# Cross attention sums from turned blocks of value columns, and an output that is stored in lots

**Profile.** One profiled execution on the slowest core, in us unless ns is written; L12 is line 12 of the kernel. 1 busy time (PEld: TensorE's weight loads), 2 busy tenths in 40 slices (PEclk: granted clock), 3 DMA queues, 4 the chain that ended last, 5 costly groups with the idle time before them and its releaser, 6 DMA issues. The chain is left out here.

```text
span 7434.9 us, 201698 instructions
## 1 busy us (share of the span) xinstructions
PE 6230.4 (84%) x70112; PEld 4529.6 (61%) x70113; DVE 5200.7 (70%) x11279; ACT 3757.2 (51%) x7739; POOL 2815.2 (38%) x4787
## 2 busy tenths in 40 slices
PE   6879999988458898888889888888988888699483
PEld 5768999854225566666656666666666665588341
DVE  6965666552337888888888888888888887443564
ACT  2323333312136666666667666666666666354121
POOL 2310000030325555555555555555555555000403
PEclk9988888889768999999999999999999999787597
DMA  1000000012300000000000000000000000000323
GB/s 32 0 18 5 4 4 4 10 62 75 95 14 14 15 12 15 15 15 12 15 15 15 12 15 15 14 14 15 15 12 15 15 15 7 13 10 6 113 63 95
DMA packets 136087, 172.77 MB, mean 23 GB/s; under 512 B 29104, under 2 KB 110096, under 8 KB 135184
## 3 DMA queue, kind: packets, MB, share of 16 engines
q1 hardware_dynamic: 122896, 135.34, 6.0%
q0 software_dynamic: 13056, 35.67, 1.5%
HBM read 128.74 MB, written 42.21 MB: 23 GB/s over the span
## 5 line engine op out<-in xcount | busy, mean ns | idle before, releaser
L2419 DVE TENSOR_TENSOR d_kq<-d_qkv,d_pre 128x512 f32<-128x512 f32 x768 | 527.3, 687 | 150.6 <-issue 146.9
L2384 DVE SCALAR_TENSOR_TENSOR d_y<-d_ps_kv,d_head,d_y 128x504 f32<-128x504 f32 (+2 forms) x768 | 561.5, 731 | 56.7 <-ACT d_y L2599 38.4
L1502 POOL MEMSET m_earlier<- 128x64 f32 x2 | 0.3, 152 | 1565.8 <-POOLq L2992 1565.8
L2758 PE MATMUL d_ps_kv<-d_xnT,d_wqkv 128*128 (+1 forms) x1024 | 552.3, 665 | 23.2 <-DVE d_y L2384 11.8
L2836 PE MATMUL d_ps_tx<-d_W,d_NT 64*64 64x64 f32 x10240 | 466.8, 234 | 100.9 <-DVE d_W L2467 98.7
L2836 PEld LDWEIGHTS d_ps_tx<-d_W,d_NT 64*64 64x64 f32 x10240 | 379.2, 143 | 261.8 <-issue 255.2
L2823 PE MATMUL d_ps_level<-d_kq,d_ks 128*64 128x64 f32 x10240 | 493.9, 246 | 1.2 <-ACT d_vT L2563 0.7
L2262 POOL TENSOR_TENSOR d_roots<-d_radicand,d_power 128x20 f32<-128x20 f32 x128 | 459.4, 3589 | 10.0
L2823 PEld LDWEIGHTS d_ps_level<-d_kq,d_ks 128*64 128x64 f32 x10240 | 399.2, 154 | 63.5 <-issue 14.9
L2591 ACT COPY d_T<-d_ps_tx 128x128 f32<-128x128 f32 x640 | 172.3, 269 | 514.1 <-PE d_ps_tx L2836 505.0
L2848 PE MATMUL d_ps_tx<-d_T,d_W 64*64 64x64 f32 x8192 | 373.6, 234 | 59.8 <-ACT d_T L2591 59.8
(11 more groups left out here) (461 smaller groups left out, 17210.7 us busy)
## 6 DMA issues: line engine op xcount, KB each, us to landing
d_wqkv<-in_d_wqkv SPq DMA_DIRECT2D x128, 384.0 KB, 3.1
m_xg<-m_rows_in SPq DMA_DIRECT2D x144, 128.0 KB, 2.0
m_rows_out<-m_ye SPq DMA_DIRECT2D x144, 128.0 KB, 1.7
b_ctx<-in_ctx SPq DMA_DIRECT2D x64, 128.0 KB, 2.0
d_wg<-in_d_wg SPq DMA_DIRECT2D x128, 64.0 KB, 2.6
x_sb<-in_x SPq DMA_DIRECT2D x8, 512.0 KB, 7.5
m_wgu<-in_m_wgu SPq DMA_DIRECT2D x2, 2048.0 KB
out<-x_sb SPq DMA_DIRECT2D x8, 512.0 KB
```

Source lines behind the costliest of these rows:

```text
L2384: ins = nc.vector.scalar_tensor_tensor(out3, in3, head[A.i][:, tap:tap + 1], out3, ALU.mult, ALU.add)
L2419: nc.vector.tensor_tensor(dst, src, by, ALU.mult).then_inc(sems["kq_ready"], 1)
L2758: last = nc.tensor.matmul(ps_qkv[j], wqkv[u.i][:, j, kt, :], xnT[:, kt, tokens(u)], start=(kt == 0), stop=(kt == KT - 1))
```

**Old kernel.**

- median of 3 runs: 7435.34 us (7430.4 to 7435.43)
- profiled execution: 7436.66 us, its span 7434.9 us
- mean granted TensorE clock: 0.877 of full speed
- busy share of the span: PE 84%, PEld 61%, DVE 70%, ACT 51%, POOL 38%
- stages that the change touches: layer 0's cross attention some 420 to 1481 us, layer 1's some 6384 to 6873 us, tail 7330 to 7435 us

**Computes.**

```python
def _L0_xattn_ref(hidden_states, attention_mask, adapter, Wq, Wk, Wv, Wo, gate):   # 32 heads of 8
    ...                      # q, k, v of hidden_states; q and k are rotated
    scores = jnp.einsum('bhqd,bhkd->bhqk', q, k) * inv_sqrt_d
    scores = scores + attention_mask
    ...
    w = jax.nn.softmax(scores.astype(jnp.float32), axis=-1).astype(q.dtype)
    attn_output = jnp.einsum('bhqk,bhkd->bhqd', w, v)
    ...                      # a_k, a_v of the adapter (the context), same Wk and Wv
    a_scores = jnp.einsum('bhqd,bhkd->bhqk', q, a_k) * inv_sqrt_d
    a_scores = jnp.tanh(gate) * jax.nn.softmax(a_scores.astype(jnp.float32), axis=-1).astype(q.dtype)
    attn_output = attn_output + jnp.einsum('bhqk,bhkd->bhqd', a_scores, a_v)
    ...
    return attn_output @ Wo

def _L1_xattn_ref(x, context, Wq, Wk, Wv):                                         # 32 heads of 8
    ...                      # q of x, k and v of context
    q = _rmsnorm(q)
    k = _rmsnorm(k)
    scores = jnp.einsum('bhnd,bhmd->bhnm', q, k) * scale
    attn = jax.nn.softmax(scores, axis=-1)
    out = jnp.einsum('bhnm,bhmd->bhnd', attn, v)
    return out.transpose(0, 2, 1, 3).reshape(b, n, NHEADS * HEAD_DIM)
```

**Patch.**

1. Layer 0: `attend` holds 32 value columns still (two heads of 8 values, a one and padding up to WIDE = 16) and moves 64 columns of probabilities, at four places of the array (`tile_position`). The sums come out turned, value by token, so ScalarE copies them out (`attended_out`, into `attT`) and TensorE turns them back with four transposes (`turn_back`). Both happen for the self and for the adapter attention. `weigh_*` reads with a stride of 16.
2. Layer 1: the same, with 32 matmuls in place of 64 and 16 small matmuls that turn back; the values go out in two copies, for the two halves of a tile.
3. The orders of the steps on TensorE, VectorE and ScalarE are rewritten in both; in layer 1 the attend is made one tile earlier.
4. The large clears of the prologues move to GpSimd; VectorE waits for the value blocks (`blocks_cleared`) and sets the columns of ones in 16 (layer 1: 4) small memsets.
5. The mixture's `back` has 32 places instead of 8 and lies in the buffer `xn`. In `l1_mixture` SyncE stores x in eight lots, each as soon as its four tiles have been added; the stores at the end of `build` are gone.

```diff
 def l0_cross_attention
+            @block.gpsimd
+            def _(pool):
+                for i in range(2):
+                    for blocks in (vblk[i], avblk[i]):
+                        nc.gpsimd.memset(blocks[:, :, :, :, :], 0.0).then_inc(sems["blocks_cleared"], 1)
+                for i in range(2):
+                    nc.gpsimd.memset(qkpad[i][:, :, :, :], 0.0).then_inc(sems["cleared"], 1)
+                    nc.gpsimd.memset(apad[i][:, :, :], 0.0).then_inc(sems["cleared"], 1)
...
+                    for k in range(QUADS):
+                        for b in range(SEQS):
+                            for r in range(PER):
+                                c = k * PER + r
+                                at = k * P + b * S
+                                last = nc.tensor.matmul(ps_b[r * SLOT:(r + 1) * SLOT, at:at + S], blocks[u.i][:, b, c, :, :].rearrange("p j d -> p (j d)"),
+                                                        pT[kind][:, c, b * S:(b + 1) * S], start=True, stop=True, tile_position=(0, r * SLOT))
...
+                def turn_back(u, kind):
+                    pe.wait_ge(sems[f"attT_{kind}"], u.n)
+                    for k in range(QUADS):
+                        last = nc.tensor.transpose(ps_b[:, k * P:(k + 1) * P], attT[:, k, :], ident[:, :])
...
+                def attended_out(u, kind):
+                    act.wait_ge(sems[f"attended_{kind}"], u.n)
+                    nc.scalar.copy(attT[:, :, :], ps_b.rearrange("p (k n) -> p k n", k=QUADS)).then_inc(sems[f"attT_{kind}"], 1)
...
 def l1_cross_attention
-                        for b in range(SEQS):
-                            rows = slice(b * S, (b + 1) * S)
-                            last = nc.tensor.matmul(ps_v[rows, h * (XD + 1):(h + 1) * (XD + 1)], probs[u.i][rows, h, :], v[u.i][rows, h, :], start=True, stop=True)
+                        c, slot = divmod(h, P // SLOT)
+                        r = slot * SLOT
+                        last = nc.tensor.matmul(ps_v[r:r + SLOT, c * S:(c + 1) * S], vblk[u.i][:, h, :, :].rearrange("p b d -> p (b d)"), probs[u.i][:, h, :],
+                                                start=True, stop=True, tile_position=(0, r))
...
+                def turn_back(u):
+                    pe.wait_ge(sems["attT_ready"], u.n)
+                    for c in range(CHUNKS):
...
 def mixture
+                if clamped:
+                    for c in range(LOTS):
+                        ts = slice(c * TILES // LOTS, (c + 1) * TILES // LOTS)
+                        sp.wait_ge(sems["added"], ts.stop * PICKS)
+                        sp.dma_start(w["rows_stored"][:, ts, :], x_sb[:, ts, :]).then_inc(sems["stored"], 16)
+                    sp.wait_ge(sems["stored"], 16 * LOTS)
```

More of the change, by code:

```diff
@@ L977, in attend, with turn_self_back, turn_adapter_back @@
                         pe.wait_ge(sems[f"p{bank}_ready"], u.n * 4 - (2 if kind == SELF else 0))
-                    for b in range(SEQS):
-                        toks = slice(b * S, (b + 1) * S)
-                        for c in range(DUOS):
-                            last = nc.tensor.matmul(ps_b[toks, c * VW:(c + 1) * VW], pT[kind][:, c, toks], blocks[u.i][:, b, c, :, :].rearrange("p j d -> p (j d)"), start=True, stop=True)
-                    last.then_inc(sems[f"attended_{kind}"], 1)
+                    for k in range(QUADS):
+                        for b in range(SEQS):
+                            for r in range(PER):
[3 more added lines that the diff above has]
+                                                        pT[kind][:, c, b * S:(b + 1) * S], start=True, stop=True, tile_position=(0, r * SLOT))
+                    last.then_inc(sems[f"attended_{kind}"], 1)
+                def turn_back(u, kind):
+                    pe.wait_ge(sems[f"attT_{kind}"], u.n)
+                    for k in range(QUADS):
+                        last = nc.tensor.transpose(ps_b[:, k * P:(k + 1) * P], attT[:, k, :], ident[:, :])
+                    last.then_inc(sems[f"back_{kind}"], 1)
+                def turn_self_back(u):
+                    turn_back(u, SELF)
+                def turn_adapter_back(u):
+                    turn_back(u, ADAPTER)
                 def attend_self(u):
@@ L1127, in _ @@
                         sp.dma_start(cx[i][:, :], ctx_tiles[pair * 2 + (i + 2), :, :]).then_inc(sems[f"ctx_loaded{i}"], 16)
+            @block.gpsimd
+            def _(pool):
+                for i in range(2):
+                    nc.gpsimd.memset(vblk[i][:, :, :, :], 0.0).then_inc(sems["blocks_cleared"], 1)
+                for i in range(2):
+                    nc.gpsimd.memset(qkpad[i][:, :, :, :], 0.0).then_inc(sems["cleared"], 1)
             @block.vector
@@ L1132, in _ @@
                 first = Steps(dve, sems["prologue_step"])
+                dve.wait_ge(sems["blocks_cleared"], 2)
                 for i in range(2):
-                    first(nc.vector.memset(qkpad[i][:, :, :, :], 0.0))
-                    first(nc.vector.memset(v[i][:, :, XD:XD + 1], 1.0))
+                    for b in range(SEQS):
+                        first(nc.vector.memset(vblk[i][b * S:(b + 1) * S, :, b, XD:XD + 1], 1.0))
                 first.settle()
@@ L1227, in values_out, with attended_out @@
                     wait_positive(act, sems["attended_ps"], u.n - 2)
-                    nc.scalar.copy(v[u.i][:, :, 0:XD], ps_v[:, 0:D].rearrange("p (h d) -> p h d", h=XH)).then_inc(sems["v_ready"], 1)
+                    for b in range(SEQS):
+                        rows = slice(b * S, (b + 1) * S)
+                        last = nc.scalar.copy(vblk[u.i][rows, :, b, 0:XD], ps_v[rows, 0:D].rearrange("p (h d) -> p h d", h=XH))
+                    last.then_inc(sems["v_ready"], 1)
+                def attended_out(u):
+                    act.wait_ge(sems["attended_ps"], u.n)
+                    wait_positive(act, sems["back_ps"], u.n - 1)
+                    nc.scalar.copy(attT[:, :, :], ps_v.rearrange("p (c n) -> p c n", c=CHUNKS)).then_inc(sems["attT_ready"], 1)
                 def keys_out(u):
@@ L1336, in tensor_step @@
                     if C:
-                        project_context(C)
-                tile_steps(pe, tensor_step, TILES)
+                        scores(C)
+                    if D:
+                        turn_back(D)
+                    if B:
+                        slots(B, 0)
+                    if A:
+                        project_pairs(A)
+                    if B:
+                        project_context(B)
+                        slots(B, 1)
+                tile_steps(pe, tensor_step, TILES, 5)
 E = 8
@@ L2988, in build @@
             mine = nc.snapshot_sems()
-            phase(nc, x_sb, ident, w)
+            phase(nc, x_sb, ident, {**w, "rows_stored": out_tiles})
             nc.clear_and_free_semaphores(nc.allocated_since(mine))
             nc.all_engine_barrier()
-        with nc.Block() as block:
-            @block.sync
-            def _(sp):
-                for c in range(LOTS):
-                    sp.dma_start(out_tiles[:, c * per:(c + 1) * per, :], x_sb[:, c * per:(c + 1) * per, :]).then_inc(stored, 16)
-                sp.wait_ge(stored, 16 * LOTS)
 PHASES = [l0_attention, l0_cross_attention, l0_mixture, delta_attention, l1_cross_attention, l1_mixture]
```

189 lines of the change are left out of this document (104 added, 85 removed).

**Predicted.** The prediction took TensorE to set both cross attentions, at a reduced clock. From 7436.66 us it took 138 (layer 0), 107 (layer 1), 6 (prologues) and 9 (output), giving 7177, range 7100 to 7315.

**Effect.** Change in run time: -3.4%.

The changed kernel takes 7184.61 us in the median of 4 runs (7178.88 to 7187.44), the kernel before 7434.73 us in the runs beside it: a ratio of 0.9664 with a 95% interval of 0.9647 to 0.9681. The forecast was 7177 in a range of 7100 to 7315.

A forecast was written before the change was run, and what follows sets the result against it.

The forecast's parts named there:

- 1.05 us: Both cross attentions: time of one new attend, taken from trace rows of layer 0's first attention; the old took 3.63 in layer 0.
- The chain of 26.1 us: Layer 0's cross attention: one turn of the loop through TensorE and VectorE takes 26.1 us a tile, hand-overs included; -138 us.
- 11% and 17%: Share of tile time in layer 0 and layer 1 expected back if TensorE's time at the lower clock goes.
- Rival 5: Both cross attentions: TensorE waits more, the clock falls to 1.2 GHz throughout, the kernel gets slower, 8072 us; chance 0.04.
- Rival 2: Both cross attentions: the clock stays as it is; 28.5 and 12.0 us a tile, 7307 us in all; chance 0.16.
- half of 6.7 and of 4.6 us: Time per tile remaining at 1.2 GHz in layer 0 and layer 1; half counts where it falls on the loop.
- 10.2 us a tile: Layer 1's cross attention: expected tile time, TensorE's floor plus waits, against 13.64 before; -107 us.
- the 0.6 of waits: Layer 1's cross attention: 0.6 us a tile added for waits, with ScalarE's value copies between project_context and the next attend.
- the floor of 9.6: Layer 1's cross attention: TensorE's own work per tile without waits, 9.6 us.
- the 1.6 for what comes behind it: End of the kernel: 1.6 us for what the last barrier does behind the last store.
- the bound of 12: Output: largest gain allowed for storing in eight lots, -12 us, where -9 was forecast.
- 22.95: Layer 0's cross attention: TensorE's own work per tile after the change, 22.95 us.

The follow-up runs named there:

- the wait put back: The kernel of the add between, with TensorE's values in layer 0 held until the adapter subtraction is done: 7207.49 us.
- one copy earlier: Kernel with layer 0's cross attention in the old order and layer 1's in the new; adapter probabilities copied out between mask and shift on VectorE: 7198.60 us.
- layer 1 alone: The kernel before, with only layer 1's cross attention taken from the changed kernel: 7335.40 us.
- the three with an old order: Changed kernel with old step orders in both cross attentions (7198.77 us), in layer 0 only (7139.08), and the latter with one copy earlier (7198.60).
- the add between: Changed kernel with layer 0's add of an older tile placed between maximum and subtraction of the adapter scores on VectorE: 7298.87 us.
- the alignment: Changed kernel with the loop over the mixtures' jobs put at a multiple of 256 bytes: 7186.28 us.

**Why the prediction was right, point by point.**

*The attends.* 1.05 us were expected and 1.03 measured in both stages; the price from the earlier trace rows was the one to take.

*Layer 0.* The chain of 26.1 us was right as a whole: 25.8 to 26.0 in tiles at full clock, with the wait of the values for the add as its new link. One detail of what was to be seen was wrong: VectorE has a second wait over 1 us, 2.61 for the turned probabilities that stand behind the values on TensorE. That the stage comes out at 143 is in part luck, since what the text left out cancelled. The new order takes longer to its first add (91.8 us from the start of the statistics, 80.8 before). From first to last add it saves 148.8, more than the 138 forecast, and 19 of these lie in the last two intervals alone (24.3 and 17.3 us, where it was 30.6 and 29.7).

*The clock.* The forecast took 11% and 17% as given back, and gave the other case 0.16. They were given back for the most part (0.98) and wholly (1.00), but the text had no cause for it, only the row of a stage with 14% idle and clock 1.00, so this was luck as far as the text goes. The runs show that it hangs on little: with one wait of TensorE moved to another place, layer 0's stage falls to 0.85 and loses most of what the change gained there, and with the wait put back it recovers. With the old attend layer 1's clock falls to 0.72 in the new order. Why it falls stays open. Rival 5, more waits and so a lower clock, had the wrong sign in layer 0: in the run with one copy earlier TensorE waits 3.35 us in a tile at a clock of 1.00. Rival 2's price does not follow from its words: half of 6.7 and of 4.6 us would give 29.5 and 12.5 us a tile, some 7352 in all and above the range; 28.5 and 12.0 take only a part of that, without a reason.

*Layer 1.* 10.2 us a tile were expected and 9.8 measured; of the 0.6 of waits 0.5 are there, ahead of the attend, and the floor of 9.6 was some 0.35 too high (94.4% of 9.8 is 9.25). By that the 31 tiles would gain 119 us; the stage gained 108.9, near the 108 forecast. The difference lies in the loop's first and last tiles, for which the text had no term: one of the first intervals between adds takes 29.4 us, where the longest before was 25.4. So this agreement, too, is in part luck.

*Prologue and output.* The statistics start 5.6 us earlier (5 forecast). The tail gave 13.3 instead of 9. The last store's 3.5 us was right and the 1.6 for what comes behind it nearly so (1.4). What the text left standing is the 4.0 us between the end of the last add and the first store, in which the phase was closed before `build` could store; they went as well, and the bound of 12 was too low.

*The part that was not forecast* is 16.4 us more in the first mixture, `delta_attention` and the second mixture, which the sum had put at nothing. It is nearly all of the difference between the 265.6 us that the changed stages gave (143.4 + 108.9 + 13.3) and the 249.2 of the whole. Runs that change no step of those phases show the same size, and the edit that only moves code changes them too. The times repeat: `delta_attention` takes 4073.4 or 4073.5 us in four kernels (layer 1 alone and the three with an old order) and 4087.1 or 4087.2 in three (the changed kernel, the add between and the wait put back); the other kernels lie between 4076.8 and 4090.4. A scatter between runs would not repeat like that. That the place of the code sets these times is argued, not shown: the alignment moved one loop as expected and another against it, and what rule there is stays open.

**What to carry to other kernels.**

A stage where TensorE is always busy and the engines hand work round is priced by walking the loop through the engines, instruction by instruction, once the work that bounds it is cut: the floor of the busiest engine (22.95) would have been 3 us too low. Walk the loop's start and end as well; here they were worth 10 to 20 us. Read the granted clock by stage before and after each edit: moving a short wait in TensorE's queue can cost more than it saves, so such an edit is timed, not assumed. Look too for where a wait comes up again when it has been taken away. Try the form of an operation and the order around it apart from each other; here the form carried layer 0 and the old order was the better one for it.

**What was not expected of the hardware.**

A wait of 1.05 us put ahead of the values in TensorE's queue, where one of 1.43 us stood ahead of the self scores, raised the granted clock from 0.85 to 0.96 and cut 91 us, with TensorE busy 277.60 and 276.37 us of 300. In layer 1 the stage in which TensorE waits more (87% busy, old order) has 0.91 and the one in which it waits less (94%, new order) has 1.00. The two differ in their order too, so a share of busy time does not tell the clock. Phases of the same steps changed by up to 15 us when other code was edited (4902.0 against 4917.4 us).
